# GpSimd's last period: batch 2's second and third quarters are gathered at earlier points

## The chip, the cores and the metric

One kernel runs on one core of a Trainium2 chip. The metric is the device time of one execution in microseconds (us); the median of several executions is compared. A profile shows one of them, engine by engine: PE is the matrix engine (its clock is 2.4 GHz at a granted clock of 1.00 and 1.2 GHz at 0.50), DVE the vector engine, ACT the scalar engine, POOL the GpSimd engine, and SP the engine whose queue issues most transfers.

## The reference

Four batches of 1024 tokens with 128 features pass through two time-mixing layers, a layer norm, a mixture of experts, and a last layer norm. Cut to the part that the change touches:

```python
x = layernorm(x + attn(x))
logits = x @ router_w + router_b                 # 8 experts, the best 2 of each token
top, idx = top_k(logits, 2); probs = softmax(top)
einp[e, pos] += x                                # scatter into expert slots, capacity 307
o[e] = (silu((einp[e] @ w_fc[e] + b_fc[e]) * (einp[e] @ w_gate[e] + b_gate[e]))) @ w_proj[e] + b_proj[e]
ffn = sum_k probs[k] * o[idx[k], pos[k]]         # gather back, weighted sum
out = layernorm(x + ffn)
```

## The kernel before, in words

The batches are pipelined in four periods, b = 0 to 3. A period runs the expert layers of batch b, in 32 points: point 4e + j is column chunk j (of four) of expert e. At every point PE computes the pair of hidden products (lines 760 to 762, into a pair of PSUM tiles used in turn), ACT copies the gate part (line 966), and DVE multiplies them (line 1309, `prod`, counted by the semaphore `prod_made`). PE may start point p when the product of point p - 2 is done. Every expert ends with a projection (line 777) whose result DVE copies out (line 1321, `o_sb`, counted by `o_copied`).

All other work is placed by hand into the points of each engine's own program, and each engine runs its program strictly in that order. What an engine waits for, holds back everything that stands behind it on that engine.

In the last period, b = 3, three kinds of POOL work meet:

- gathers: batch 2's expert results are fetched, one indirect transfer for each of 16 columns c (line 1567; columns 0 to 3 are quarter 0 of the tokens, 4 to 7 quarter 1, 8 to 11 quarter 2, 12 to 15 quarter 3). They land in `picked`. `GATHERS_LAST` gives the points of columns 0 to 11; columns 12 to 15 follow the period. The first gather of a quarter waits until the same quarter of batch 1 has been stored from `picked` to the output (`out_stored[q]`).
- returns: batch 3's own results go to the tensor `returned`, three transfers for each expert e but the last (line 1532, `send_back`; points 4(e + 2) + i, so points 8, 9, 10, 12, 13, 14 and so on to 30, and three more behind the period).
- the power that gives the reciprocal standard deviation of a finished quarter (line 1577, `final_rstd`): of batch 1's quarters 1, 2 and 3 at points 0, 3 and 8, and of batch 2's quarters 0, 1 and 2 at points 14, 21 and 29.

At a point POOL issues gathers first, then returns, then powers. Each gather or return at point p first waits for the products of the points before p (`pace`).

DVE's program in the last period has, behind the product of the point named: the last norm of batch 1's quarter 3 at point 12 and of batch 2's quarter 0 at point 17 (line 1297, each waits for its power on POOL), and the first sum of batch 2's quarter 1 at point 18 and quarter 2 at point 26 (line 1255, each waits for the four gathers of its quarter). The next product stands behind each of these.

SP's program in the last period waits at the head of expert e for `o_copied` of that expert, and moves one row (line 487, `load_last_row`). Behind it, at expert 0, it issues the output stores of batch 1's quarters 1 and 2, and at expert 1 that of quarter 3 (line 509, `store_out`, from `OUT_STORES_LAST`).

At the end of the kernel, the loads of `returned` into `x_mid` (line 439) wait for all returns of experts 0 to 6; PE adds the last expert (line 819, needs the last `o_sb`), then the loaded picks (line 829), and the last norms and stores follow.

The order that the period gives each point on POOL:

```python
                    if point in gathers and b >= gathers[point][0]:
                        pace(b, point)
                        gather(b - gathers[point][0], gathers[point][1])
                    ...
                    if b == LAST and point in RETURNS:
                        pace(b, point)
                        send_back(*RETURNS[point])
                    for behind, q in rstds.get(point, ()):
                        if b >= behind:
                            final_rstd(b - behind, q)
```

Of the kernel before, what the change touches and what calls it, by code (L numbers as in the profile page):

```python
# [16 lines left out]
TILES = T // P  # L17
HT = TILES // 2
HALF = HT * P
QUARTERS = 4  # L20
QT = TILES // QUARTERS
E, K, H = 8, 2, 512
# [10 lines left out]
LAST = B - 1  # L33
# [84 lines left out]

GATHERS = {**{p: (2, 12 + p) for p in range(0, 4)}, **{p: (1, p - 4) for p in range(4, 9)},
           **{p: (1, p - 20) for p in range(25, 32)}}  # L120
GATHERS_LAST = {**{p: (1, p - 4) for p in range(4, 8)}, **{9 + 2 * i: (1, 4 + i) for i in range(8)}}
GATHERS_AHEAD = {**{p: (2, 12 + p) for p in range(0, 4)}, **{p: (1, p - 4) for p in range(4, 9)},
                 **{p: (1, p - 16) for p in range(21, 32)}}
POOL_COMBINE = {0: [(2, 1)], 3: [(2, 2)], 8: [(2, 3)], 14: [(1, 0)]}
# [21 lines left out]
def scatters_at(b, point):  # L146

    if b + 1 == LAST:
        return [n for n in range(K * TILES) if SCATTER_FROM + 3 * n // 4 == point]
    return [n for n in range(K * TILES) if SCATTER_FROM + n == point]  # L150


def nth(b, per, k):

    return b * per + k
# [18 lines left out]
def stored(b, i):  # L174

    return len([c for c in range(E * (b + 1)) if c % OUT_RING == i])


def later(b):

    return b > 0


def time_mix_moe(nc, h, ln_w, ln_b, Wk, Wv, Wr, Wo, router_w, router_b, w_fc, b_fc, w_gate, b_gate,
                 w_proj, b_proj, out):
    with ExitStack() as ctx:
# [691 lines left out]
        def _(act):  # L878
# [49 lines left out]
            def lead(b, _):  # L928

                act.wait_ge(gap_made, nth(b, 1, 1))  # L930
                nc.scalar.activation(gaps[:, b, :, :].rearrange("p j o -> p (j o)"), gap[:, :], ACT.Tanh, scale=0.5)\
                  .then_inc(gap_turned, 1)
# [117 lines left out]
        def _(dve):  # L1050
# [51 lines left out]
            def skip_sum(b, _):  # L1102

                dve.wait_ge(x_added, step(b, 1))
                dve.wait_ge(normed_made[0], step(b, 1))
                nc.vector.tensor_tensor(x_in[:, b % 2, :, :], x_in[:, b % 2, :, :], x_mid[:, b % 2, :, :], ALU.add)\
                  .then_inc(skip_made, 1)
# [377 lines left out]
        def _(pool):  # L1485
# [18 lines left out]
            def scatter(b, c):  # L1504
                if c == 0:
                    pool.wait_ge(homes_made, 3)
                    pool.wait_ge(rows_made, nth(b, 1, 1))
                    pool.wait_ge(gap_turned, nth(b, 1, 1))
                    pool.wait_ge(normed_made[1], step(b, 5))
                    if later(b):  # L1510
                        for g in range(GROUPS):
                            pool.wait_ge(slots_loaded[g], nth(b - 1, 16, 16))
                    else:
                        pool.wait_ge(rows_zeroed, 16 * GROUPS)
                nc.gpsimd.indirect_dma_start(  # L1515
                    out=slot_rows, out_offset=bass.IndirectOffsetOnAxis(ap=row_to[:, c:c + 1], axis=0),
                    in_=x_rows[:, b, c // K, :], in_offset=None, bounds_check=ROWS - 1, oob_is_err=False)\
                  .then_inc(scattered, 16)

            def number_tokens():  # L1520
                pool.wait_ge(out_made, step(LAST, 3))
                nc.gpsimd.iota(tokens, pattern=[[K, T]], base=0, channel_multiplier=0,
                               allow_small_or_imprecise_dtypes=True).then_inc(tokens_made, 1)

            def send_back(e, i):
                c = LAST * E + e
                if e == 0 and i == 0:
                    pool.wait_ge(home_made, 1)
                    pool.wait_ge(returned_blank, 16 * 2)
                if i == 0:  # L1530
                    pool.wait_ge(o_copied, nth(LAST, E, e + 1))
                nc.gpsimd.indirect_dma_start(  # L1532
                    out=returned,
                    out_offset=bass.IndirectOffsetOnAxis(ap=home[:, PARTS * e + i:PARTS * e + i + 1], axis=0),
                    in_=o_sb[0:PART, c % OUT_RING, i, :], in_offset=None, bounds_check=K * T - 1, oob_is_err=False)\
                  .then_inc(sent_back[c % OUT_RING], 16)
# [19 lines left out]
            def gather(b, c):  # L1556
                j, k = divmod(c, K)
                q = j // QT
                if c == 0:
                    for i in range(OUT_RING):  # L1560
                        pool.wait_ge(o_stored[i], 16 * stored(b, i))
                    if not later(b):
                        pool.wait_ge(weights_turned, 1)
                        pool.wait_ge(logits_made, 2)
                if later(b) and c % (K * QT) == 0:
                    pool.wait_ge(out_stored[q], nth(b, 16, 0))
                nc.gpsimd.indirect_dma_start(  # L1567
                    out=picked[:, j, k, :], out_offset=None, in_=expert_rows[b % 2],
                    in_offset=bass.IndirectOffsetOnAxis(ap=row_from[:, b % RING, c:c + 1], axis=0),
                    bounds_check=E * SLOTS - 1, oob_is_err=False).then_inc(gathered[q], 16)  # L1570

            def final_rstd(b, q):
                tiles = slice(QT * q, QT * (q + 1))
                if later(b):
                    pool.wait_ge(y_normed, nth(b, QUARTERS, 0))
                pool.wait_ge(y_shifted_made, nth(b, QUARTERS, q + 1))
                nc.gpsimd.tensor_tensor(y_rstd[:, tiles], y_shifted[:, tiles], power[:, 0:QT], ALU.pow)\
                  .then_inc(y_rstd_made, 1)
# [7 lines left out]
            def pace(b, point):  # L1586

                if nth(b, POINTS, point):
                    pool.wait_ge(prod_made, nth(b, POINTS, point))

            def period(b):
                gathers = GATHERS_LAST if b == LAST else GATHERS_AHEAD if b + 1 == LAST else GATHERS
                rstds = POOL_COMBINE if b < LAST else POOL_COMBINE_LAST
                for point in range(POINTS):
                    if point in gathers and b >= gathers[point][0]:
                        pace(b, point)
                        gather(b - gathers[point][0], gathers[point][1])
                    if b + 1 < B:
                        for n in scatters_at(b, point):
                            pace(b, point)  # L1600
                            scatter(b + 1, n)
                    if b + 1 == LAST and point == 2:
                        number_tokens()
# [6 lines that stand above are left out]
                    if b + 1 < B:  # L1610
                        for name, n in POOL_ROUTE.get(point, ()):
                            stages[name](b + 1, n)
                    if b + 2 < B:
                        for name, n in POOL_MIX.get(point, ()):
                            stages[name](b + 2, n)
                    if b + 3 < B:
                        for name, n in POOL_AHEAD.get(point, ()):
                            stages[name](b + 3, n)
# [25 lines left out]
            for b in range(B):  # L1644
                period(b)
            for i in range(PARTS):
                send_back(E - 2, i)
            for c in range(K * QT * (QUARTERS - 1), K * TILES):
                gather(LAST - 1, c)
            for q in range(QUARTERS):  # L1650
                rstd_of_last(q)
# [22 lines left out]
```

## Time and profile before

| what | value |
|---|---|
| median of 3 runs | 361.35 us (360.01 to 361.44) |
| the profiled execution | 361.08 us, its span 359.4 us, mean granted clock 0.978 |
| PE busy | 324.9 us (90%) |
| DVE busy | 266.8 us (74%) |
| POOL busy | 193.0 us (54%) |
| ACT busy | 169.4 us (47%) |
| chain that ended last | PE 54%, DVE 16%, issue 11%, POOL 8%, DMA 5% |

The span runs from the first to the last instruction; what the execution's time has beyond it, 1.7 us, lies around the program. Shares are averages over the whole execution; the last period takes from about 282 to 341 us, and the tail the rest. In a timeline row the figures are the start, the busy time and the instruction, and in brackets the engine's idle time just before it and what ended it; "issue" stands for the engine's own overhead. A releaser is inferred, and of several semaphores the one that came last by the profile is named.

### The profile page before, as it was taken

Reading aid. Unit: us, or ns where it says so; the run is one execution under the profiler, and the core shown is the slowest. Engines: PE = TensorE matmul, PEld = TensorE weight load, DVE = VectorE, ACT = ScalarE, POOL = GpSimd, SP = SyncE. Lnnn points to the kernel's source line nnn. Section 1 sums busy time; section 2 is a strip of 40 time slices with the busy share of each in tenths; the row PEclk is TensorE's granted clock in tenths of the full one; section 3 lists DMA queues with packets and bytes.
Section 4 is the critical chain, followed back from the end, with each engine's and each line's share of the span. In section 5 each row is a group of like instructions: output and inputs, shape, how many; then the busy total and the mean of one; then the engine's idle time right before and its main releaser. Section 6 shows DMA issues by size and latency. Waiting matters only on the chain.

```text
span 359.4 us, 7208 instructions
## 1 busy us (share of the span) xinstructions
PE 324.9 (90%) x2338; PEld 285.0 (79%) x2338; DVE 266.8 (74%) x888; ACT 169.4 (47%) x312; POOL 193.0 (54%) x204
## 2 busy tenths in 40 slices
PE   6969794959999999999999999999999999988990
PEld 2656553549988979999879699999999889978890
DVE  6699899597866777978788778988445788676524
ACT  1635533526453544554535455545455453545304
POOL 4164258761054463224453865855777555878762
PEclk9999998798999999999999999999999999999996
DMA  7938943342003114211111545213137512111152
GB/s 198 242 61 129 279 132 103 100 108 60 21 22 107 32 52 121 77 37 34 49 44 32 184 118 124 67 38 103 59 100 206 85 29 61 35 50 42 46 169 74
DMA packets 61248, 32.63 MB, mean 91 GB/s; under 512 B 15995, under 2 KB 58823, under 8 KB 61210
## 3 DMA queue, kind: packets, MB, share of 16 engines
q1 hardware_dynamic: 55322, 23.43, 26.8%
q0 software_dynamic: 4256, 7.94, 7.7%
q10 hardware_dynamic: 1632, 0.79, 0.8%
q8 instruction: 19, 0.31, 0.4%
q14 instruction: 19, 0.16, 0.1%
HBM read 19.01 MB, written 13.69 MB: 91 GB/s over the span
## 4 chain that ended last, share of the span: by engine, by line
PE 54%; DVE 16%; issue 11%; POOL 8%; DMA 5%; ACT 3%; POOLq 0%; DVEq 0%; SPq 0%; ACTq 0%
PE ps_o L777 16%; POOL slot_rows L1515 5%; DVE prod L1309 3%; PE bank L621 3%; PE bank L631 2%; PE pair0g L760 2%; PE bank L633 2%; PE bank L738 2%; PE pair1g L760 2%; PE bank L601 2%; DMA slot_in<-slot_rows 2%; DVE kv_sb L1125 2%; PE pair0g L762 2%; PE pair0g L761 2%; PE ps_o L574 1%
## 5 line engine op out<-in xcount | busy, mean ns | idle before, releaser
L777 PE MATMUL ps_o<-proj_sb,hidden 128*104 128x128 f32 x768 | 96.3, 273 | 1.1 <-DVE o_sb L1321 1.0
L1515 POOL DMA_INDIRECT slot_rows<-x_rows,row_to x64 | 72.7, 1136 | 41.9 <-DVE prod L1309 24.7
L777 PEld LDWEIGHTS ps_o<-proj_sb,hidden 128*104 128x104 f32 x768 | 90.1, 170 | 2.6 <-ACT hidden L973 1.4
L1567 POOL DMA_INDIRECT picked<-expert_rows,row_from x48 | 50.0, 1041 | 35.4 <-DVE prod L1309 24.8
L966 ACT ACTIVATE gate_s<-pair0g,bgate_sb 128x308 f32<-128x308 f32 x64 | 33.1, 517 | 72.7 <-PE pair0g L762 71.2
L1309 DVE SCALAR_TENSOR_TENSOR prod<-pair1h,bfc_sb,gate_s 128x308 f32<-128x308 f32 x64 | 34.1, 534 | 22.8 <-ACT gate_s L966 22.6
L973 ACT ACTIVATE hidden<-prod 128x616 f32<-128x616 f32 x64 | 45.5, 711 | 9.2 <-DVE prod L1309 9.1
L1491 POOL TENSOR_TENSOR rstd<-shifted,power 128x4 f32<-128x4 f32 x24 | 25.3, 1055 | 37.3 <-DVE shifted L1078 37.1
L1309 DVE SCALAR_TENSOR_TENSOR prod<-pair0h,bfc_sb,gate_s 128x308 f32<-128x308 f32 x64 | 34.1, 533 | 14.8 <-ACT gate_s L966 13.9
L966 ACT ACTIVATE gate_s<-pair1g,bgate_sb 128x308 f32<-128x308 f32 x64 | 32.9, 514 | 24.6 <-PE pair1g L762 24.0
L760 PE MATMUL pair1g<-slotT_hi,gate_hi 128*128 128x308 f32 x64 | 26.1, 408 | 3.2 <-DVE prod L1309 3.1
L1532 POOL DMA_INDIRECT returned<-o_sb,home x21 | 22.1, 1052 | 9.7 <-DVE prod L1309 4.9
L760 PE MATMUL pair0g<-slotT_hi,gate_hi 128*128 128x308 f32 x64 | 25.7, 402 | 1.4 <-DVE prod L1309 1.1
L1321 DVE TENSOR_TENSOR o_sb<-ps_o,bproj_sb 104x384 f32<-104x384 f32 x32 | 17.7, 552 | 5.2 <-PE ps_o L777 4.6
L1164 DVE TENSOR_TENSOR slotT_lo<-bank,slotT_hi 128x512 fp32r<-128x512 f32 x20 | 13.7, 687 | 10.0 <-ACT slotT_hi L950 10.0
L1125 DVE TENSOR_TENSOR_SCAN kv_sb<-decay,kv_sb 128x512 f32<-128x512 f32 x16 | 20.1, 1254 | 0.6
L760 PE MATMUL pair0h<-slotT_hi,fc_hi 128*128 128x308 f32 x64 | 19.7, 307 | 0.0
L762 PE MATMUL pair0h<-slotT_hi,fc_lo 128*128 128x308 f32 x64 | 19.6, 307 | 0.0
L762 PE MATMUL pair0g<-slotT_hi,gate_lo 128*128 128x308 f32 x64 | 19.6, 307 | 0.0
L761 PE MATMUL pair0h<-slotT_lo,fc_hi 128*128 128x308 f32 x64 | 19.6, 307 | 0.0
L761 PE MATMUL pair0g<-slotT_lo,gate_hi 128*128 128x308 f32 x64 | 19.6, 307 | 0.0
L761 PE MATMUL pair1g<-slotT_lo,gate_hi 128*128 128x308 f32 x64 | 19.6, 306 | 0.0
(236 smaller groups left out, 744.0 us busy)
## 6 DMA issues: line engine op xcount, KB each, us to landing
slot_in<-slot_rows SPq DMA_DIRECT2D x20, 260.0 KB, 3.7
expert_rows<-o_sb SPq DMA_DIRECT2D x24, 156.0 KB
x_in<-in_L_attn_h SPq DMA_DIRECT2D x4, 512.0 KB, 5.6
x_rows<-in_L_ffn_w_gate SPq DMA_DIRECT2D x8, 256.0 KB, 3.9
x_rows<-in_L_ffn_w_c_fc SPq DMA_DIRECT2D x8, 256.0 KB, 4.1
proj_sb<-in_L_ffn_w_c_proj SPq DMA_DIRECT2D x8, 256.0 KB, 5.3
out<-picked SPq DMA_DIRECT2D x12, 128.0 KB, 2.8
slot_rows<-slot_in SPq DMA_DIRECT2D x5, 260.0 KB, 6.8
```

Of the source, the lines that this page charges most:

```text
L760: nc.tensor.matmul(ps, hi[:, e, chunk], slotT_hi[:, cols], start=True, stop=False)
L761: nc.tensor.matmul(ps, hi[:, e, chunk], slotT_lo[:, cols], start=False, stop=False)
L762: nc.tensor.matmul(ps, lo[:, e, chunk], slotT_hi[:, cols], start=False, stop=True).then_inc(made, 1)
L777: mm = nc.tensor.matmul(ps_o[0:PART, P * part:P * part + P], hidden[:, e % 2, c, PART * part:PART * part + PART], proj_sb[:, e, c, :], sta ...
L966: nc.scalar.activation(gate_s[:, c % 2, :], pair[c % 2][0][:, 0:COLS], ACT.Identity, bias=bgate_sb[:, e, j:j + 1]).then_inc(g_copied, 1)
L973: nc.scalar.activation(hidden[:, e % 2, 2 * i:2 * i + 2, 0:COLS], prod[:, e % 2, 2 * i:2 * i + 2, :], ACT.Silu).then_inc(hidden_made, 1)
L1125: nc.vector.tensor_tensor_scan(kv_sb[:, lo:hi], decay[:, :], kv_sb[:, lo:hi], kv_sb[:, lo - 1:lo] if n % 2 else 0.0, ALU.mult, ALU.add)\
L1309: nc.vector.scalar_tensor_tensor(prod[:, e % 2, j, :], pair[c % 2][1][:, 0:COLS], bfc_sb[:, e, j:j + 1], gate_s[:, c % 2, :], ALU.add, ALU ...
L1491: nc.gpsimd.tensor_tensor(rstd[:, r, norm, tiles], shifted[:, r, norm, tiles], power[:, 0:HT], ALU.pow)\
L1515: nc.gpsimd.indirect_dma_start(out=slot_rows, out_offset=bass.IndirectOffsetOnAxis(ap=row_to[:, c:c + 1], axis=0), in_=x_rows[:, b, c // K ...
L1532: nc.gpsimd.indirect_dma_start(out=returned, out_offset=bass.IndirectOffsetOnAxis(ap=home[:, PARTS * e + i:PARTS * e + i + 1], axis=0), in ...
L1567: nc.gpsimd.indirect_dma_start(out=picked[:, j, k, :], out_offset=None, in_=expert_rows[b % 2], in_offset=bass.IndirectOffsetOnAxis(ap=row ...
```

## The change

Three edits, all in the order in which POOL issues gathers of batch 2 in the last period. Columns 0 to 3 keep their points (4 to 7). Columns 4, 5, 6, 7 move from points 9, 11, 13, 15 to points 7, 8, 9, 10. Columns 8, 9, 10, 11 move from points 17, 19, 21, 23 to points 13, 15, 17, 19. Columns 12 to 15 stay behind the period, where the list is only given a name. A point may now hold more than one gather (point 7 holds two). No instruction is added or taken away.

```diff
-GATHERS_LAST = {**{p: (1, p - 4) for p in range(4, 8)}, **{9 + 2 * i: (1, 4 + i) for i in range(8)}}
+GATHERS_LAST = {4: (0,), 5: (1,), 6: (2,), 7: (3, 4), 8: (5,), 9: (6,), 10: (7,), 13: (8,), 15: (9,), 17: (10,),
+                19: (11,)}
+GATHERS_AFTER = range(12, K * TILES)
...
             def period(b):
-                gathers = GATHERS_LAST if b == LAST else GATHERS_AHEAD if b + 1 == LAST else GATHERS
+                gathers = {} if b == LAST else GATHERS_AHEAD if b + 1 == LAST else GATHERS
                 rstds = POOL_COMBINE if b < LAST else POOL_COMBINE_LAST
                 for point in range(POINTS):
                     if point in gathers and b >= gathers[point][0]:
                         pace(b, point)
                         gather(b - gathers[point][0], gathers[point][1])
+                    if b == LAST:
+                        for c in GATHERS_LAST.get(point, ()):
+                            pace(b, point)
+                            gather(LAST - 1, c)
...
-            for c in range(K * QT * (QUARTERS - 1), K * TILES):
+            for c in GATHERS_AFTER:
                 gather(LAST - 1, c)
```

## Rows read from the trace of the kernel before

**Rows 1.** The page's first part: busy time, share of the span, instructions.

```profile
PE 324.9 (90%) x2338; PEld 285.0 (79%) x2338; DVE 266.8 (74%) x888; ACT 169.4 (47%) x312; POOL 193.0 (54%) x204
```

**Rows 2.** The chain that ended last, its tail: start, us, engine, tile, line.

```profile
340.64 2.52 DMA returned<-o_sb,home
343.18 3.52 DMA x_mid<-returned
```

**Rows 3.** Timeline of PE, last period and tail: start, us, instruction, idle before.

```profile
314.36 0.38 PE L760 MATMUL pair0g<-slotT_hi,gate_hi 128*128 128x308 f32 x1
...
317.19 0.41 PE L760 MATMUL pair1g<-slotT_hi,gate_hi 128*128 128x308 f32 x1 [1.30 <-DVE prod L1309]
...
331.55 0.41 PE L760 MATMUL pair1g<-slotT_hi,gate_hi 128*128 128x308 f32 x1 [0.98 <-DVE prod L1309]
...
346.83 0.46 PE L829 MATMUL bank<-x_mid,mixed 128*128 128x128 f32 x2 [0.21 <-DMA x_mid<-returned]
```

**Rows 4.** Timeline of POOL in the last period.

```profile
293.28 1.00 POOL L1567 DMA_INDIRECT picked<-expert_rows,row_from  x1 [0.34 <-issue]
297.88 1.06 POOL L1532 DMA_INDIRECT returned<-o_sb,home  x1 [3.60 <-DVE prod L1309]
298.95 0.76 POOL L1577 TENSOR_TENSOR y_rstd<-y_shifted,power 128x2 f32<-128x2 f32 x1
301.50 1.22 POOL L1567 DMA_INDIRECT picked<-expert_rows,row_from  x1 [1.79 <-DVE prod L1309]
303.02 1.05 POOL L1532 DMA_INDIRECT returned<-o_sb,home  x1 [0.31 <-issue]
...
312.37 0.75 POOL L1577 TENSOR_TENSOR y_rstd<-y_shifted,power 128x2 f32<-128x2 f32 x1
313.32 1.14 POOL L1567 DMA_INDIRECT picked<-expert_rows,row_from  x1 [0.20 <-issue]
...
333.38 1.00 POOL L1532 DMA_INDIRECT returned<-o_sb,home  x1 [0.49 <-DVE prod L1309]
...
340.64 1.25 POOL L1532 DMA_INDIRECT returned<-o_sb,home  x1 [0.30 <-issue]
```

**Rows 5.** Timeline of SP's queue: the first two output stores of the last period.

```profile
297.59 2.28 SPq L509 DMA_DIRECT2D out<-picked  x2
```

**Rows 6.** Line 509, landing of the first store, then of the one at 318.70.

```profile
DMA to landing us min/median/max: 3.1/3.1/3.1
...
DMA to landing us min/median/max: 2.0/2.0/2.0
```

**Rows 7.** Timeline of DVE in the last period.

```profile
303.57 0.62 DVE L1297 TENSOR_SCALAR picked<-picked,y_moments,y_rstd 128x128 f32<-128x128 f32 x2
...
313.16 0.60 DVE L1297 TENSOR_SCALAR picked<-picked,y_moments,y_rstd 128x128 f32<-128x128 f32 x2 [2.44 <-POOL y_rstd L1577]
313.68 0.53 DVE L1309 SCALAR_TENSOR_TENSOR prod<-pair0h,bfc_sb,gate_s 128x308 f32<-128x308 f32 x1
...
316.06 0.63 DVE L1255 SCALAR_TENSOR_TENSOR picked<-picked,share,x_rows 128x128 f32<-128x128 f32 x2 [1.25 <-DMA picked<-expert_rows,row_from]
...
330.43 0.62 DVE L1255 SCALAR_TENSOR_TENSOR picked<-picked,share,x_rows 128x128 f32<-128x128 f32 x2 [2.53 <-DMA picked<-expert_rows,row_from]
...
336.36 0.56 DVE L1321 TENSOR_TENSOR o_sb<-ps_o,bproj_sb 104x384 f32<-104x384 f32 x1 [0.57 <-PE ps_o L777]
```

**Rows 8.** Timeline of PE, two longer idle times early in the execution.

```profile
25.09 0.63 PE L601 MATMUL bank<-ident,normed 128*128 128x128 f32 x4 [1.76 <-DVE normed L1098]
...
79.05 0.63 PE L738 MATMUL bank<-ident,slot_in 128*128 128x128 f32 x4 [3.68 <-DMA slot_in<-slot_rows]
```

**Rows 9.** Busy time by stretch: PE, PEld, DVE, ACT, POOL, granted clock, DMA.

```profile
77.01:80.42 3.41, 1.11 (x8) 0.84 (x8) 3.31 (x17) 0.60 (x1) 2.19 (x2) 1.00 0.90 234
80.42:83.83 3.41, 3.06 (x14) 2.93 (x13) 2.55 (x9) 1.71 (x3) 1.19 (x2) 0.50 0.65 161
...
25.80:29.20 3.40, 3.40 (x13) 1.81 (x12) 3.26 (x20) 2.11 (x3) 3.09 (x3) 1.00 0.76 10
```

## The prediction

> **What bounds the kernel now.** I read the busy shares first: PE is busy 90% of the span, POOL 54% [rows 1]. The average hides the last period, so I read the end of the chain of waits next, then the timelines of PE, POOL and DVE there. The chain's end is POOL's: the last return of expert 6 starts at 340.64, lands, releases the load of the picks, and PE goes on at 346.83 [rows 2]. PE had waited only 0.21 for it [rows 3], so PE's chain and POOL's chain end level. A gain needs both to get shorter; a loss needs only one to get longer.
>
> POOL's timeline shows why its chain counts. POOL runs without a real pause from 301.50 to 340.64 [rows 4]. From 313.32 to 333.38 lie 14 transfers and one power in 20.06 us: 1.35 a transfer (1.05 busy, 0.3 issue) and about 1.2 for the power. Where POOL waits before that, the places are 294.28 to 297.88 and 299.71 to 301.50 [rows 4]. DVE in turn waits three times for POOL: 2.44 for the power of batch 2's quarter 0 (point 17), 1.25 for column 7 (point 18), 2.53 for column 11 (point 26) [rows 7]. PE, which runs up to two points ahead of DVE, feels 1.30 of the first two and 0.98 of the third [rows 3]. So 2.28 us of PE time is all that the change can win, if POOL's chain lets it.
>
> **What holds column 4 now.** This is the point that decides. The row at 301.50 names a product as releaser, but the code has POOL wait there for the store of batch 1's quarter 1 as well. SP issues that store only behind the row move that waits for the first expert's result; the issue is at 297.59 [rows 5], and it landed 3.1 later [rows 6], at 300.7. POOL's start at 301.50 is 0.8 behind that. Column 4 is therefore held by the store and not by its place at point 9, and nothing in the change makes SP issue the store earlier.
>
> **The change part by part.** No instruction is added; the 12 gathers, 21 returns and six powers cost what they did. Only the order on POOL differs.
>
> Column 4 at point 7: POOL reaches it behind column 3, at about 294.6 [rows 4], and stops there until the store lands. Behind it in POOL's queue now stand column 5, the first return, and the power of batch 1's quarter 3, which before ran in this gap at 297.88 and 298.95 [rows 4]. So the earlier place fills no idle time: it takes work out of it. That return and that power cost 1.35 and 0.65 (the power follows a transfer without the 0.3 of issue: from 312.37 to 313.32 is 0.95 [rows 4]). POOL's queue gets 2.0 longer behind column 4.
>
> When column 4 goes: at the latest at 301.50, as now. At the earliest at 300.4, if the store lands as fast as the later one, in 2.0 [rows 6], plus the 0.8. I take 301.1, nearer to its own row: the first return's transfer no longer runs beside the store, all else is as before. (The Trainium skill, "DMA: Bandwidth & Descriptors", section "Issuing engines are not separate DMA queues", says that transfers issued by different engines run on the same 16 DMA engines and interleave; it would put the start before 301.50, and no run here shows by how much.)
>
> First new wait, DVE point 12: POOL issues column 4 at 301.1, column 5, the return at 303.8, and the power ends at 305.6. DVE comes to the norm of batch 1's quarter 3 at 303.57 [rows 7], so it waits 2.1, where it waited for nothing. The 2.53 wait of today cost PE 0.98 [rows 3, 7]; this one I put at 0.7.
>
> Second, DVE point 17: up to the power of batch 2's quarter 0, POOL now has columns 4 to 8 and six returns, 11 transfers, and one power ahead: 11 x 1.35 - 0.3 + 0.65 = 15.2, so it starts at 316.3 and ends at 317.05, against 313.12 now [rows 4]: 3.9 later. DVE goes on at 317.05 instead of 313.16.
>
> PE at points 20 and 21: now 4.03 us lie between DVE's 313.16 and PE's 317.19, and 1.25 of them is the wait for column 7 [rows 3, 7]. Column 7 is now issued at about 308.5, so that wait goes: 317.05 + 2.78 = 319.85, PE is 2.65 late at point 21. Before that it waits at point 20 for the product behind the norm, which ends 1.05 after the norm starts [rows 7]: 318.1. PE would have begun point 20 at 314.36 plus 0.7 [rows 3], that is 315.1: an idle time of 3.0, less the last overlapping matmul before it, about 2.9.
>
> Third, the wait for column 11 at point 26: column 11 is issued at about 324 instead of 327.77, and DVE comes there at about 330.6 (327.9 now, plus 2.65). The wait of 2.53 goes, and PE gets its 0.98 back: 2.65 - 0.98 = 1.7 late.
>
> POOL's own chain: 2.0 longer, 0.4 earlier at column 4, and the 0.2 of slack at 333.38 [rows 4] used up: its last return 1.4 later, at 342.0. The last result but one is copied at 336.92 [rows 7], 1.7 later 338.6, and 0.8 behind it is 339.4 for the first of three returns: the last at 342.1. Both chains are 1.5 late at 346.83, with the 0.21 of slack spent. The rest of the tail only moves.
>
> What this makes of PE's clock: the granted clock fell to 0.50 (1.2 GHz) at 80.42 and stayed there for 3.41 us, after PE had been idle for 3.68 until 79.05 [rows 8, 9]. After an idle time of 1.76, at 25.09, it stayed at 1.00 [rows 8, 9]. The new idle time of 2.9 at point 20 lies between, nearer to the first. PE was busy 3.06 of the 3.41 us at 0.50; the same work takes half at 1.00, so the price is 1.53. PE is the bound behind point 21, and nothing hides it: PE is then 1.7 + 1.5 = 3.2 late; the last result but one at 340.1, the last return at 343.7 (3.1 later). (The Trainium skill, "TensorE: Matmul & The Clock Gate", section "HAM oscillation", has waits between groups of matmuls put the array back to the reduced clock, which the rows at 79.05 and 80.42 agree with. It is the rule that speaks against this change: with it the sum is 3.1, without it 1.5.)
>
> **The rivals.** All are reckoned on the profiled execution's own 361.08; the median is 0.27 above it.
>
> - Forecast: the queue behind column 4 and one stretch at half clock, 361.08 + 3.1 = 364.2. For it: the store's place in SP's program, a full POOL queue, and an idle time of PE nearer to 3.68 than to 1.76.
> - The same queue with no fall of the clock: 361.08 + 1.5 = 362.6. Its bounds: with column 4 at 300.4 all is 0.7 less, PE's idle time is 2.2, and the time 361.9; at 301.50 it is 0.4 more, 363.0.
> - Even: DVE's new waits at points 12 and 17 are hidden by PE's lead, and the three old ones pay for them: 361.1. It needs a POOL queue with at least 1.5 us of slack behind 301.50; the rows show 0.2.
> - Faster: the store has landed when POOL comes to point 7, so columns 4 and 5 fill the gap of 3.6 before 297.88. Then the three old waits go, PE gains 2.28, and POOL's queue 2.7: 361.08 - 2.3 = 358.8. It decides from a landing before about 297; the issue at 297.59 speaks against it.
>
> **How the numbers follow.** I give 0.50 to the forecast, 0.32 to the queue without the clock, 0.10 to even, 0.08 to faster. About 0.5% (1.8 us) is what a measurement of this kernel can tell from no change: 359.5 to 363.2. Even and three quarters of the second case lie within: 0.10 + 0.25 = 0.35. Slower: 0.50 + 0.07 = 0.57. Faster: 0.08. The range leaves out faster and little of the rest: from 361.0, which is even, to 365.0, which is the forecast with column 4 at 301.50 and the median's 0.27.
>
> **What the changed profile would show.** POOL idle from about 294.6 to 301 ahead of column 4; the first return and batch 1's last power behind column 5, at about 304; DVE waiting about 2 at point 12 and over 4 at point 17 (2.44 + 3.9 - 2.1), and no longer at the first sums of points 18 and 26; one idle time of PE of about 2.9 near 318, no wait near 331; the granted clock at 0.50 for some 3 us after it; the last return at 342 to 344. I am wrong if column 4 starts before 298, if the power of batch 2's quarter 0 ends before 315, or if PE's idle time near 318 is under 2; with the clock at 1.00 throughout, the second case holds.

## The result, and the profile after

Ten timed executions of the changed kernel have a median of 362.45 us, ten of the kernel before 360.98: 1.47 us more, a ratio of 1.0043 with a 95% interval of 1.0024 to 1.0062. The profiled execution took 362.85 against 361.08, 1.77 more, with a span of 361.1. A second set of twelve executions, changed_again in the experiments below, gave 361.97 against 361.20, a ratio of 1.0017 (0.9992 to 1.0042), an interval that would allow no change at all. By these medians the change costs some 0.8 to 1.5 us, clear of noise in the first set alone. The forecast was 3.1 more. The loss is there and in the place that was named; its size is about half of what was forecast. In the experiments one execution of stores_first took 831.89 us and has no trace, so the numbers of that kernel are those of its five others.

POOL's timeline of the changed kernel, the rows that answer to [rows 4]:

```profile
293.19 0.99 POOL L1569 DMA_INDIRECT picked<-expert_rows,row_from  x1 [0.34 <-issue]
300.96 0.99 POOL L1569 DMA_INDIRECT picked<-expert_rows,row_from  x1 [6.78 <-DMA out<-picked]
...
303.56 1.06 POOL L1534 DMA_INDIRECT returned<-o_sb,home  x1 [0.30 <-DVE prod L1311]
304.62 0.77 POOL L1579 TENSOR_TENSOR y_rstd<-y_shifted,power 128x2 f32<-128x2 f32 x1
...
316.05 0.74 POOL L1579 TENSOR_TENSOR y_rstd<-y_shifted,power 128x2 f32<-128x2 f32 x1
...
335.00 1.00 POOL L1534 DMA_INDIRECT returned<-o_sb,home  x1 [1.32 <-DVE prod L1311]
...
342.43 1.00 POOL L1534 DMA_INDIRECT returned<-o_sb,home  x1 [0.30 <-issue]
```

Column 4 stands 6.78 us idle behind column 3, and now the trace itself names the output store as its releaser. The first return and batch 1's last power, which ran in this gap before, start at 303.56 and 304.62. The power of batch 2's quarter 0 starts at 316.05 instead of 312.37. At 335.00 POOL waits 1.32 for a result that comes late, and its last return starts at 342.43 instead of 340.64.

DVE's timeline, answering to [rows 7]:

```profile
305.42 0.66 DVE L1299 TENSOR_SCALAR picked<-picked,y_moments,y_rstd 128x128 f32<-128x128 f32 x2 [1.88 <-POOL y_rstd L1579]
...
316.83 0.60 DVE L1299 TENSOR_SCALAR picked<-picked,y_moments,y_rstd 128x128 f32<-128x128 f32 x2 [5.42 <-POOL y_rstd L1579]
...
318.39 0.63 DVE L1257 SCALAR_TENSOR_TENSOR picked<-picked,share,x_rows 128x128 f32<-128x128 f32 x2
...
331.32 0.64 DVE L1257 SCALAR_TENSOR_TENSOR picked<-picked,share,x_rows 128x128 f32<-128x128 f32 x2
```

The two waits for gathers (1.25 and 2.53 before) are gone: the first sums at 318.39 and 331.32 start at once. In their place stand 1.88 at point 12 and 5.42 at point 17, both for powers. PE's timeline, answering to [rows 3], and the busy time by stretch (PE, PEld, DVE, ACT, POOL, granted clock, DMA):

```profile
306.58 0.41 PE L762 MATMUL pair1g<-slotT_hi,gate_hi 128*128 128x308 f32 x1 [0.34 <-DVE prod L1311]
...
318.02 0.38 PE L762 MATMUL pair0g<-slotT_hi,gate_hi 128*128 128x308 f32 x1 [2.91 <-DVE prod L1311]
```

```profile
315.40:318.80 3.40, 0.78 (x5) 0.81 (x6) 1.97 (x6) 0.08 (x1) 2.87 (x4) 1.00 0.01 0
318.80:322.20 3.40, 3.40 (x17) 3.02 (x16) 3.33 (x13) 2.14 (x4) 2.79 (x3) 0.50 0.20 56
322.20:325.60 3.40, 3.40 (x30) 3.28 (x29) 1.69 (x4) 1.23 (x3) 2.48 (x4) 1.00 0.15 42
```

PE was idle for 2.91 us ahead of point 20, and behind that its granted clock was 0.50 for 3.4 us: 17 matmuls in a stretch where the next one holds 30. PE's first wait for the picks, 0.21 before, is gone: PE itself is now the later one at the end.

### The profile page after: what moved, and what is told of

It reads as the page before. It is cut to its first block, busy times and chain, and to the rows that moved or that the text cites. A ratio compares the mean times of both kernels' runs of the same rounds, so it can differ in the third digit from the quotient of the medians.

```text
span 361.1 us, 7208 instructions
## 1 busy us (share of the span) xinstructions
PE 326.7 (90%) x2338; PEld 286.5 (79%) x2338; DVE 266.4 (74%) x888; ACT 169.1 (47%) x312; POOL 191.3 (53%) x204
## 4 chain that ended last, share of the span: by engine, by line
PE 61%; DVE 15%; issue 10%; POOL 7%; DMA 3%; ACT 3%; POOLq 0%; DVEq 0%; ACTq 0%; SPq 0%
PE ps_o L779 18%; POOL slot_rows L1517 4%; DVE prod L1311 3%; PE bank L623 3%; PE pair0g L762 2%; PE bank L633 2%; PE bank L740 2%; PE bank L635 2%; PE ps_o L576 2%; PE pair1g L762 2%; PE pair0g L763 2%; PE pair0g L764 2%; PE bank L603 2%; DVE kv_sb L1127 2%; DMA slot_in<-slot_rows 2%
## 5 line engine op out<-in xcount | busy, mean ns | idle before, releaser
L762 PE MATMUL pair1h<-slotT_hi,fc_hi 128*128 128x308 f32 x64 | 19.7, 307 | 0.0
L764 PE MATMUL pair1h<-slotT_hi,fc_lo 128*128 128x308 f32 x64 | 19.6, 307 | 0.0
L763 PE MATMUL pair1h<-slotT_lo,fc_hi 128*128 128x308 f32 x64 | 19.6, 307 | 0.0
```

Of the source, the lines that this page charges most:

```text
L762: nc.tensor.matmul(ps, hi[:, e, chunk], slotT_hi[:, cols], start=True, stop=False)
L763: nc.tensor.matmul(ps, hi[:, e, chunk], slotT_lo[:, cols], start=False, stop=False)
L764: nc.tensor.matmul(ps, lo[:, e, chunk], slotT_hi[:, cols], start=False, stop=True).then_inc(made, 1)
```

## The experiments

Executions differ by up to 2.7 us in where the last period starts, before any work that was changed. The traces are therefore compared inside the last period. The table gives PE's start of a point, counted from its start of point 4 in the same execution, less the same difference in the first profile of the kernel before (us, + is later). The column "return" is the start of POOL's last return, counted from point 3 in the same way; "clock" is the granted clock behind the waits of points 20 and 21 (for before_stores_first, behind point 29). A wait at a point is the idle time of the engine just before its work for that point.

| kernel | 15 | 20 | 21 | 22 | 28 | 29 | 31 | return | clock |
|---|---|---|---|---|---|---|---|---|---|
| before_look_1 | -0.01 | -0.02 | 0.07 | 0.07 | 0.07 | 0.11 | 0.11 | 0.10 | 1.00 |
| before_look_2 | -0.02 | -0.03 | -0.02 | -0.02 | -0.02 | 0.04 | 0.04 | 0.06 | 1.00 |
| changed, first profile | 0.57 | 3.76 | 2.68 | 3.60 | 3.60 | 2.45 | 2.15 | 1.90 | 0.50 |
| changed_again | 1.13 | 4.32 | 3.87 | 3.96 | 3.96 | 2.82 | 2.52 | 2.26 | 0.50 |
| changed_look | 0.98 | 4.18 | 3.22 | 4.00 | 4.01 | 2.87 | 2.57 | 2.31 | 0.50 |
| stores_first | 0.00 | -0.04 | -1.59 | -1.79 | -1.80 | -2.95 | -3.24 | -3.50 | 1.00 |
| filled | 0.99 | 4.19 | 2.85 | 2.86 | 2.86 | 1.71 | 1.41 | 1.16 | 1.00 |
| norms_later | 0.00 | -0.03 | -1.59 | -1.78 | 0.54 | -0.62 | -0.66 | 0.91 | 1.00 |
| second_only | 0.63 | 2.43 | 1.07 | 1.07 | 1.07 | 1.06 | 1.06 | 1.05 | 1.00 |
| third_only | 0.00 | 1.35 | 1.34 | 2.65 | 2.76 | 1.62 | 1.32 | 1.06 | 0.50 |
| behind_return | -0.01 | 2.66 | 1.32 | 2.66 | 2.71 | 1.57 | 1.27 | 1.01 | 0.51 |
| before_stores_first | 0.00 | -0.04 | -1.35 | -1.35 | -1.36 | -0.77 | 0.87 | 0.59 | 0.50 |

From PE's start of point 4 to the end of the span, the three profiles of the kernel before take 72.8, 73.1 and 73.1 us, and those of the changed kernel 74.6, 74.9 and 74.9. So inside the last period and the tail the change costs 1.8 us, more than the medians show. In the same way stores_first takes 68.9 us and in its second set 69.2, filled 74.9 (part of it a slow load, below), and each of the other five kernels 73.3 to 73.4.

**Is the store what holds column 4?** The stores of batch 1's quarters 1 and 2 are put ahead of the row move of expert 0, in the changed kernel:

```diff
                     if b == LAST:
+                        if e == 0:
+                            store_out(LAST - 2, 1)
+                            store_out(LAST - 2, 2)
                         load_last_row(e)
...
-OUT_STORES_LAST = {0: [(2, 1), (2, 2)], 1: [(2, 3)], 3: [(1, 0)], 5: [(1, 1)]}
+OUT_STORES_LAST = {1: [(2, 3)], 3: [(1, 0)], 5: [(1, 1)]}
```

> The changed kernel, and SP issues the output stores of batch 1's quarters 1 and 2 ahead of the row move of expert 0, not behind it. Theory (column 4 is held by that store, and the return and power behind it make POOL's queue 2.0 longer): column 4 starts at about 294.5 instead of 300.96, the power of batch 2's quarter 0 ends near 311, the waits at points 12 and 17 go, PE gets its 2.28 of waits back, the last return starts near 338: about 2.3 under the kernel before, 358.7. Rival (the order of the gathers itself costs the time, wherever the store stands): as the changed kernel, 362.4.

Measured: 356.93 against 361.07, a ratio of 0.9872 (0.9846 to 0.9897). POOL's timeline, and DVE's norm of point 17:

```profile
295.63 0.99 POOL L1572 DMA_INDIRECT picked<-expert_rows,row_from  x1 [0.30 <-issue]
296.93 1.00 POOL L1572 DMA_INDIRECT picked<-expert_rows,row_from  x1 [0.31 <-issue]
298.93 1.06 POOL L1537 DMA_INDIRECT returned<-o_sb,home  x1 [0.99 <-DVE prod L1314]
...
312.09 0.74 POOL L1582 TENSOR_TENSOR y_rstd<-y_shifted,power 128x2 f32<-128x2 f32 x1
...
338.17 1.00 POOL L1537 DMA_INDIRECT returned<-o_sb,home  x1 [0.31 <-issue]
```

```profile
312.87 0.60 DVE L1302 TENSOR_SCALAR picked<-picked,y_moments,y_rstd 128x128 f32<-128x128 f32 x2 [1.11 <-POOL y_rstd L1582]
```

Columns 4 and 5 run in the gap where POOL stood idle, and PE waits for no product behind point 5. DVE's wait at point 17 is down to 1.11, where I had expected none. The same gathers in the same order now win 4 us where they lost 0.8 to 1.5: the store decides the sign. The gain is larger than the 2.28 that the idle times of PE added up to; the last section takes it apart. A second set of this kernel:

> The changed kernel with the two stores ahead of the row move, once more. Theory: column 4 near 295, no wait of PE at points 20 to 29, PE 3.2 earlier at the end than in the kernel before, 357.1. Rival (the first set of runs was a lucky one, the order is worth 2.3 at most): 358.7.

Measured: 357.74 against 361.06, a ratio of 0.9914 (0.9894 to 0.9933). PE is 3.25 earlier at point 31, as in the first set. The measured time lies between the two expectations: 358.7, a ratio of 0.9935, is just outside the interval on one side, and 357.1, a ratio of 0.9890, on the other. This version is 3.3 to 4.1 us faster than the kernel before.

**The early store without the change.** The same edit on the kernel before:

> The kernel before, with its own order of gathers, and SP issues the output stores of batch 1's quarters 1 and 2 ahead of the row move of expert 0. Theory (column 4 waits for that store before the change too): column 4 starts at about 300.0 instead of 301.50, POOL's queue is 1.5 earlier from there on, the wait of 2.44 at point 17 falls to about 1, column 11 is 1.5 earlier: 1.2 to 1.5 under the kernel before, 359.6. The change on top of it (357.1) then gains 2 to 2.5 where without it it loses 1.5. Rival (the early store gives all of the gain, the order of the gathers nothing): 357.1 here too.

Measured: 360.97 against 361.20, a ratio of 0.9986 (0.9959 to 1.0013). Neither theory gave this. Up to point 28 the first one holds (PE 1.36 earlier), then it is undone. POOL's gather of column 11, DVE's sum that waits for it, PE's wait, and two stretches:

```profile
324.75 1.05 POOL L1570 DMA_INDIRECT picked<-expert_rows,row_from  x1 [0.31 <-issue]
```

```profile
328.00 0.61 DVE L1258 SCALAR_TENSOR_TENSOR picked<-picked,share,x_rows 128x128 f32<-128x128 f32 x2 [3.12 <-DMA picked<-expert_rows,row_from]
```

```profile
329.12 0.41 PE L763 MATMUL pair1g<-slotT_hi,gate_hi 128*128 128x308 f32 x1 [1.57 <-DVE prod L1312]
```

```profile
327.50:330.40 2.90, 1.33 (x9) 1.10 (x9) 2.40 (x7) 1.41 (x3) 1.94 (x2) 1.00 0.14 37
330.40:333.80 3.40, 3.40 (x17) 3.40 (x17) 1.81 (x8) 0.13 (x1) 2.53 (x3) 0.50 0.19 55
```

Counted from point 4, DVE comes to the first sum of point 26 1.35 earlier, and column 11, though it still stands at point 23, is issued 1.35 earlier too. But the sum starts 3.25 behind that issue, and 2.66 behind it in the kernel before (327.77 to 330.43), so the wait grows from 2.53 to 3.12. PE is idle for 1.57, and behind that the clock is at 0.50 for 3.4 us, in which PE falls from 0.77 early to 0.87 late. So in this execution a slower gather and the clock eat the gain. The DMA view shows one transfer of 0.02 MB on the instruction queue between 324 and 329, and none between 327 and 332 in the kernel before; that it slowed the gather is not shown, nor that the other executions lose the gain in this way. By the medians, the two edits gain together what neither does alone.

**Which half of the change loses?** The second quarter alone (columns 8 to 11 back at 17, 19, 21, 23), then the third alone (columns 4 to 7 back at 9, 11, 13, 15):

```diff
-GATHERS_LAST = {4: (0,), 5: (1,), 6: (2,), 7: (3, 4), 8: (5,), 9: (6,), 10: (7,), 13: (8,), 15: (9,), 17: (10,),
-                19: (11,)}
+GATHERS_LAST = {4: (0,), 5: (1,), 6: (2,), 7: (3, 4), 8: (5,), 9: (6,), 10: (7,), 17: (8,), 19: (9,), 21: (10,),
+                23: (11,)}
```

> The second quarter alone: columns 4 to 7 at points 7 to 10 as in the changed kernel, columns 8 to 11 at points 17, 19, 21, 23 as before. Theory (column 4 waits for the store with a return and a power behind it): nearly the whole loss is here. POOL's last return 1.9 later than before; the power of batch 2's quarter 0 one transfer (1.35) sooner than in the changed kernel, so PE is about 1.3 late at point 21 and gets less back later, because column 11 is late again: 1.1 to 1.5 over the kernel before, 362.1 to 362.5. Rival (the third quarter's gathers ahead of that power make the loss): as before, 361.0.

```diff
-GATHERS_LAST = {4: (0,), 5: (1,), 6: (2,), 7: (3, 4), 8: (5,), 9: (6,), 10: (7,), 13: (8,), 15: (9,), 17: (10,),
-                19: (11,)}
+GATHERS_LAST = {4: (0,), 5: (1,), 6: (2,), 7: (3,), 9: (4,), 11: (5,), 13: (6, 8), 15: (7, 9), 17: (10,),
+                19: (11,)}
```

> The third quarter alone: columns 8 to 11 at points 13, 15, 17, 19 as in the changed kernel, columns 4 to 7 at points 9, 11, 13, 15 as before. Theory: POOL's queue as long as before, the power of batch 2's quarter 0 one transfer (1.35) later, PE 1.35 later at point 21, and 1.2 back where the wait for column 11 was: 0.1 over the kernel before, 361.1. Rival (the third quarter makes the loss): as the changed kernel, 362.4.

Measured: second_only 362.15 against 361.20, a ratio of 1.0022 (0.9993 to 1.0052); third_only 360.99, a ratio of 0.9981 (0.9956 to 1.0005). Each median lies where the theory had it, but the intervals overlap, and the two profiles do not tell the halves apart: at point 31 PE is 1.06 and 1.32 late, the last return 1.05 and 1.06. So that nearly the whole loss is in the second quarter is not shown. What differs is the way to it. PE's waits in second_only, and the clock behind the first:

```profile
315.16 0.38 PE L762 MATMUL pair0g<-slotT_hi,gate_hi 128*128 128x308 f32 x1 [1.53 <-DVE prod L1311]
330.99 0.41 PE L762 MATMUL pair1g<-slotT_hi,gate_hi 128*128 128x308 f32 x1 [0.97 <-DVE prod L1311]
```

```profile
317.00:320.40 3.40, 3.40 (x29) 3.09 (x28) 3.24 (x12) 2.44 (x5) 2.79 (x3) 1.00 0.22 63
```

Here the clock stays at 1.00, and PE and POOL both end 1.05 late: this is the price of the longer queue by itself. I had given POOL's last return 1.4 to 1.9. In third_only PE waited at points 20 and 21, and the clock fell, which I had not expected there:

```profile
315.74 0.38 PE L762 MATMUL pair0g<-slotT_hi,gate_hi 128*128 128x308 f32 x1 [1.15 <-DVE prod L1311]
318.56 0.60 PE L762 MATMUL pair1g<-slotT_hi,gate_hi 128*128 128x308 f32 x1 [1.29 <-DVE prod L1311]
```

**The return and the power ahead of column 4.** Columns 4 to 6 go to point 9, so that point 8 is left to the first return and the power; all else is as in the changed kernel:

```diff
-GATHERS_LAST = {4: (0,), 5: (1,), 6: (2,), 7: (3, 4), 8: (5,), 9: (6,), 10: (7,), 13: (8,), 15: (9,), 17: (10,),
+GATHERS_LAST = {4: (0,), 5: (1,), 6: (2,), 7: (3,), 9: (4, 5, 6), 10: (7,), 13: (8,), 15: (9,), 17: (10,),
```

> The changed kernel, but columns 4, 5 and 6 are gathered at point 9, behind the first return and the power of batch 1's quarter 3; column 7 at point 10 and the third quarter as in the changed kernel. Theory (the loss comes from the return and the power that stand behind column 4): no wait at point 12, column 4 near 301.4, POOL's queue as long as before; the power of batch 2's quarter 0 is still 2.7 later (columns 7 and 8 ahead of it), PE idle about 1.6 at point 20, clock at 1.00: 0.3 over the kernel before, 361.3. Rival (the loss comes from the gathers that stand ahead of that power): nearly as the changed kernel, 362.2.

Measured: 360.68 against 361.07, a ratio of 0.9990 (0.9970 to 1.0010): no loss that can be told from noise. DVE does not wait at point 12, but 5.11 at point 17, nearly as in the changed kernel. The theory had PE idle for 1.6 at point 20 with the clock at 1.00. PE was idle for 2.46, and the clock fell, as in third_only:

```profile
316.16 0.38 PE L762 MATMUL pair0g<-slotT_hi,gate_hi 128*128 128x308 f32 x1 [2.46 <-DVE prod L1311]
```

```profile
317.60:321.00 3.40, 3.40 (x16) 3.34 (x15) 3.15 (x12) 1.70 (x3) 2.49 (x4) 0.51 0.27 76
```

Still PE ends only 1.27 late here, and 2.15 to 2.57 in the changed kernel. So the wait at point 17 and the fall behind it are not the whole loss: in these profiles some 0.9 to 1.3 us of PE's lateness come from the return and the power behind column 4.

**Is it PE's chain or POOL's?** In the changed kernel the two norms of DVE that wait for POOL go to later points:

```diff
-                       11: [("second_sum", 1, 0)], 12: [("final_norm", 2, 3)], 13: [("sum_stats", 1, 0)],
-                       17: [("final_norm", 1, 0)],
+                       11: [("second_sum", 1, 0)], 13: [("sum_stats", 1, 0)], 14: [("final_norm", 2, 3)],
                        18: [("first_sum", 1, 1)], 19: [("second_sum", 1, 1)], 20: [("sum_stats", 1, 1)],
+                       21: [("final_norm", 1, 0)],
```

> The changed kernel, and DVE does the norm of batch 1's quarter 3 behind point 14 instead of 12 and that of batch 2's quarter 0 behind point 21 instead of 17, so that it does not wait for POOL. Theory (PE's chain and POOL's chain end level, each can set the end): PE's waits of 0.34 and 2.91 go, its chain is 2 us earlier than before, but the last return still starts 0.6 to 1.4 later than before: 361.6 to 362.4. Rival (PE's chain alone sets the end): 2.3 under the kernel before, 358.7.

Measured: 361.28 against 361.07, a ratio of 1.0003 (0.9983 to 1.0023). That is nearer to the theory's 361.6 than to the rival's 358.7. Two rows of PE's timeline, one of DVE's, and the stretch behind PE's wait tell why:

```profile
328.50 0.38 PE L762 MATMUL pair0g<-slotT_hi,gate_hi 128*128 128x308 f32 x1 [2.08 <-DVE prod L1311]
...
346.12 0.46 PE L831 MATMUL bank<-x_mid,mixed 128*128 128x128 f32 x2 [1.67 <-DMA x_mid<-returned]
```

```profile
327.30 0.60 DVE L1299 TENSOR_SCALAR picked<-picked,y_moments,y_rstd 128x128 f32<-128x128 f32 x2 [4.43 <-POOL y_rstd L1579]
```

```profile
328.50:331.90 3.40, 3.40 (x25) 3.16 (x26) 3.33 (x13) 1.53 (x3) 2.49 (x4) 1.00 0.19 49
```

PE is 1.78 early until point 27. Then the next norm that needs POOL's queue (batch 2's quarter 1, point 25) waits 4.43, which I had not expected, and PE ends only 0.66 early. It stands 1.67 idle ahead of the picks, as the last return is 0.91 late. POOL's chain sets the end here, and what PE is early does not show in the time. The clock stayed at 1.00 behind PE's wait of 2.08.

**What does the clock cost?** PE fills its idle time ahead of point 20 with 26 matmuls into columns of a PSUM tile that nobody reads:

```diff
                     e, j = divmod(point, HC)
+                    if b == LAST and point == 20:
+                        pe.wait_ge(g_copied, nth(LAST, POINTS, point))
+                        for _ in range(26):
+                            nc.tensor.matmul(pair[1][0][:, 320:512].rearrange("p (j d) -> p j d", d=64), ones[:, :],
+                                             ones[:, 0:64].rearrange("p (o d) -> p o d", o=1).to_broadcast([P, 3, 64]), start=True, stop=True)
                     hidden_pair(b, e, j)
```

> The changed kernel, and PE runs 26 matmuls of 192 columns whose result nobody reads ahead of point 20, some 2.1 of the 2.9 us in which it was idle. Theory (the fall of the clock behind that idle time costs about 1.2 of PE's lateness): granted clock 1.00 from 318 on, PE about 0.9 late at the end instead of 2.1, time 0.6 to 0.8 over the kernel before, 361.7. Rival (the clock's fall is hidden, by DVE's and POOL's queues): as the changed kernel, 362.4.

Measured: 362.08 against 361.07, a ratio of 1.0027 (1.0007 to 1.0047). PE's wait at point 20, its wait for the picks, and the stretch with its clock:

```profile
318.07 0.38 PE L762 MATMUL pair0g<-slotT_hi,gate_hi 128*128 128x308 f32 x1 [0.77 <-DVE prod L1316]
...
348.60 0.46 PE L831 MATMUL bank<-x_mid,mixed 128*128 128x128 f32 x2 [1.04 <-DMA x_mid<-returned]
```

```profile
318.10:321.50 3.40, 3.40 (x25) 2.85 (x25) 3.37 (x12) 2.23 (x4) 2.48 (x4) 1.00 0.13 35
```

The clock stays at 1.00. PE goes from point 21 to 22 without getting later (2.85, 2.86), where the changed kernel got 0.92 later; it ends 1.41 late instead of 2.15. POOL's last return is still 1.16 late. That PE then waits 1.04 for the picks is not the return's doing, as the chain that ended last shows:

```profile
341.30 2.29 DMA returned<-o_sb,home
343.60 4.86 DMA x_mid<-returned
```

The load of the picks took 4.86, and 3.52 in the kernel before [rows 2]. So the fall of the clock is real and dear on PE, but what it costs in the time this profile can't say, and the medians of filled and changed can't be told apart by their intervals.

> The changed kernel once more, beside the others of this set. PE's lateness against the kernel before, point by point, is expected as in its first profile (0.6 at point 15, 3.8 at point 20, 2.7 at 21, 2.1 at the end) if the granted clock falls again. If it doesn't fall, the theory (the fall costs PE about 1.2, POOL's last return sets the end without it) expects 2.5 at points 22 to 28 instead of 3.6, 1.0 to 1.3 at the end, and a time that is at most 0.7 shorter; the rival (all of the loss is the clock) expects the time of the kernel before, 361.0.

> The changed kernel, a third profile. Theory: PE idle 2.9 at point 20 as in the first two; if the granted clock falls behind it, PE is 3.6 to 4.0 late at point 22, if it stays at 1.00, 2.4 to 3.0; POOL's last return 1.9 late in both. Rival (the clock decides the time): with the clock at 1.00 the last period is as short as before.

Measured: 361.97 and, in one execution, 363.58. In changed_again PE was 0.4 to 1.2 later than expected at points 15, 20, 21 and 31. In both profiles PE was idle for 2.91 and 2.92 ahead of point 20 and the clock fell again, so the case with the clock at 1.00 was not seen in the changed kernel:

```profile
317.10:320.50 3.40, 3.00 (x12) 2.65 (x13) 3.40 (x10) 1.12 (x2) 2.70 (x3) 0.50 0.13 35
```

```profile
319.50:322.90 3.40, 3.40 (x17) 3.02 (x16) 3.29 (x13) 2.19 (x4) 2.79 (x3) 0.50 0.23 54
```

In each of these three profiles the product of point 19, which PE needs for point 21, is the floor that DVE sets: 2.42, 2.99 and 2.84 late. PE is 3.60, 3.96 and 4.00 late at point 22. In filled, where the clock stayed, PE keeps to this floor at points 21 and 22 (2.85, 2.86). So the fall cost 1.18, 0.97 and 1.16.

> The kernel before, profiled once more. Its PE waits about 1.3 at point 21 and 1.0 at point 29. Theory (a granted clock that falls behind such a wait costs PE 1.0 to 1.4, and whether it falls differs from execution to execution): this profile may show 0.50 near 318 or 331, and then PE is 1.0 to 1.4 later behind it than in the first profile. Rival (waits of this size never bring the clock down in this kernel): 1.00 throughout the last period, PE's points within 0.3 of the first profile.

Measured, with before_look_2 of which the same was expected: 361.85 and 361.59. PE waited 1.39 and 1.31 at point 21, 1.01 and 1.04 at point 29; the clock stayed at 1.00, as the rival had it, and PE's points lie within 0.11 of the first profile. The kernel before did not lose its clock in three profiles of three, the changed one lost it in three of three.

## Why the prediction was wrong, step by step

- What bounds the kernel (the two chains end level, a loss needs only one): held. norms_later made PE earlier and found POOL's chain behind it.
- Column 4 held by the store, and by SP's program: held, and shown by stores_first. It started at 300.96, forecast 301.1. The reason I gave for 301.1 instead of 301.50, that the first return no longer runs beside the store, did not show: counted from point 3, column 4 starts at 15.93, 15.43 and 15.76 in three profiles of the kernel before and at 15.50, 16.01 and 15.90 in three of the changed one. (The Trainium skill, "DMA: Bandwidth & Descriptors", section "Issuing engines are not separate DMA queues", has transfers of different engines interleave on the same 16 DMA engines; these six starts show no effect of it.)
- The first wait, 2.1 at point 12 with 0.7 on PE: 1.88 and 0.57, in later profiles up to 2.44 and 1.13.
- The second, the power ending at 317.05 and PE's idle time of 2.9: 316.79 and 2.91. Point 20 was forecast 3.7 late and was 3.76; point 21 was forecast 2.65 late and was 2.68. That near a hit at point 21 is in part luck: the product that it waits for was 2.42 late, 2.99 and 2.84 in the later profiles, and what lies above that came with the fallen clock.
- Third, the wait for column 11: it went, but gave back more than forecast. I took PE's idle time of 0.98 as what it costs. The table shows 1.15 between points 28 and 29 and 0.30 more behind point 29, 1.45 in all, in every kernel whose sum at point 26 no longer waits (changed, filled, behind_return, third_only); in second_only, where it waits on, neither is there. The last section shows where the 1.15 comes from; the 0.30 was not separated.
- The clock: the fall was forecast and came, in each of three profiles. (The Trainium skill, "TensorE: Matmul & The Clock Gate", section "HAM oscillation", has a wait between groups of matmuls do this; the rows at 318.02 and 318.80 agree, but the wait of 2.08 in norms_later left the clock at 1.00.) Its size failed: 1.53 forecast, 0.97 to 1.18 measured in the changed kernel. I had counted the stretch as PE work alone, with all of it on the path. Why 0.35 to 0.56 of it is not on the path was not separated.
- The sum: "PE is then 1.7 + 1.5 = 3.2 late" is the step that fell, by two of its terms, what the wait for column 11 gives back (0.98 taken, 1.45 measured) and the clock (1.53 taken, 0.97 to 1.18 measured). It should have read 2.65 + 1.1 - 1.45 = 2.3; measured were 2.15, 2.52 and 2.57. Less the 0.21 of slack and the rest of the tail, the profiled execution came out 1.77 above the one before.
- POOL's own chain, 1.4 forecast: 1.05 to 1.16 where PE does not hold it up (second_only, filled).

The forecast, 364.2, is therefore too high by 1.75 against the median. The second case (the queue with the clock at 1.00, 362.6) gives nearly the measured time, but not for its reason: the clock did fall in every profile of the changed kernel. That the medians lie 0.8 to 1.5 apart while the profiles lie 1.8 apart stays open: the start of the last period varies by more than that between executions, and the other timed executions have no trace.

## What to carry to other kernels

An earlier place in a strictly ordered queue is only earlier if what it waits for is there; otherwise it is a lock on all that stands behind it. Before moving a transfer forward, find the wait that ends last at its old place: a start 0.8 us behind a landing said more here than the releaser that the trace named, and moving that store too turned a loss of 0.8 to 1.5 into a gain of 3.3 to 4.1. A stall's price is read from start times behind it, point by point, and not from its idle time: the wait for column 11 showed 0.98 and gave back 1.45. And where two chains end level, making one earlier gains nothing by itself (norms_later).

## What was not expected of the hardware

The granted clock falls behind shorter waits than I had read from the trace of before, and not by their length alone: 1.15 and 1.29 in a row (third_only) and 1.57 (before_stores_first) brought it to 0.50 for 3.4 us, while 2.08 (norms_later), 1.53 (second_only) and 1.39 (before_look_1) left it at 1.00. Its cost on PE's points was 0.97 to 1.42 us each time in the stretch behind points 20 and 21 (1.42 in third_only), and 1.64 in before_stores_first (from 0.77 early at point 29 to 0.87 late at 31). And a PE idle time of 2.28 in all, once removed, made PE 3.25 earlier (stores_first): the table shows 1.59 and 0.20 for the 1.30 seen at point 21, and 1.15 and 0.29 for the 0.98 seen at point 29. PE's rows of the kernel before, ahead of that last wait, show how 0.98 can cost 1.15:

```profile
330.13 0.30 PE L761 MATMUL pair0h<-slotT_lo,fc_hi 128*128 128x308 f32 x1
330.26 0.30 PE L762 MATMUL pair0h<-slotT_hi,fc_lo 128*128 128x308 f32 x1
```

These matmuls start some 0.14 apart and each is given 0.30. Without the wait the next one would have started at about 330.40, 1.15 ahead of its 331.55 [rows 3]; the idle time counts only from the end of the last one, at 330.56.
